# Layer 1: bias and maximum laid by one matmul through a selection of distance sums, and the two heads of a pair in step

## The diff under test

The order in which a step goes through its 49 key blocks becomes the plain order of the tokens. For a key block in another strip than the queries' (a far block), one matmul of 448 columns now lays the bias of all query blocks and minus the maximum together. Its stationary operand `sel` picks, for each key, one row of distance sums, and the row of its head; its moving operand `steps` holds shifted pieces of the bias line in rows 0 to 59 and the four rows of minus the maximum in rows 60 to 63. The one query block in the key block's own column, where `steps` is zero, gets its bias by two matmuls of 64 columns (`cen_hi`, `cen_lo`). Blocks of the queries' own strip keep the four full terms. The pieces in `steps` are built once in the table stage, kept in DRAM, and loaded strip by strip into four SBUF slots, together with copies of the rows of the maximum. The order of issue changes too: both units of a slot are laid, completed and closed in the same slot.

```diff
--- before.py
+++ after.py
+    sel = np.zeros((BT, 2, HG, BT))
+    for sign in range(2):
+        h = BW - 1 - kh if sign else kh
+        left, right = CLASSES - 1 - (h + kw), h + BW - 1 - kw
+        for r in range(PICK_AT):
+            sel[r, sign] = (shift[r] == (left if group[r] < 2 else right)) * 1.0
+        for j in range(HG):
+            sel[PICK_AT + j, sign, j] = 1.0
+    sel = np.concatenate([sel, sel]).reshape(128, 2 * HG * BT)
+    part = np.where(row < PICK_AT, group, 4)
+    line_mask = np.tile(part[:, None] == np.arange(4)[None, :], (2, 1)) * 1.0
...
+            lane = lambda t: list(t[:].ap)[0]
+            for k in range(2 * FAR_STRIPS):
+                d = k - FAR_STRIPS if k < FAR_STRIPS else k - FAR_STRIPS + 1
+                up = 1 if d > 0 else -1
+                for side, line_t, first in ((0, back_hi, 65 - 8 * d if d > 0 else 72 + 8 * d),
+                                            (NB, forth_hi, 8 * d + 56 - 55 if d > 0 else -8 * d + 56 - 62)):
+                    h_step = up if side == 0 else -up
+                    src = bass.AP(line_t[:].tensor, line_t[:].offset + first, [lane(line_t), [BW, NB - 1], [h_step, BW], [1, BW]])
+                    nc.vector.tensor_copy(block_rows(steps[:, k, side:side + NB - 1, :]), src).then_inc(step_built, 1)
...
-            if t < 21:
-                return [(t // 3, t % 3 * 2 + h) for h in range(2)]
-            if t < 24:
-                return [((t - 21) * 2 + h, NB - 1) for h in range(2)]
-            return [(NB - 1, NB - 1)] * 2
+            return [divmod(min(2 * t + h, NB * NB - 1), NB) for h in range(2)]
+
+        def far_strips(n):
+
+            return [kh for kh in range(NB) if kh != n % NB]
+
+        def last_pair(kh):
+
+            t = (kh * NB + NB - 1) // 2
+            return 2 * t + 1 if t < 24 else NP - 1
+
+        strip_done = lambda q: (q // FAR_STRIPS) * 98 + 2 * last_pair(far_strips(q // FAR_STRIPS)[q % FAR_STRIPS]) + 2
...
+            def load_steps(q):
+                n, slot = q // FAR_STRIPS, q % TS
+                d = far_strips(n)[q % FAR_STRIPS] - n % NB
+                t = scr["steps"][d + FAR_STRIPS if d < 0 else d + FAR_STRIPS - 1]
+                if q >= TS:
+                    sp.wait_ge(exp_ready, strip_done(q - TS))
+                for e in range(2):
+                    src = bass.AP(t.tensor, t.offset, [[NR * BT, PICK_AT], [BT, NB], [1, CH]])
+                    sp.dma_start(steps[e * BT:e * BT + PICK_AT, slot, :, :], src).then_inc(steps_in[slot], 16)
+
+            def load_rows(q):
+                n, slot = q // FAR_STRIPS, q % TS
+                sp.wait_ge(rows_copied, n + 1)
+                if q >= TS:
+                    sp.wait_ge(exp_ready, strip_done(q - TS))
+                for e in range(2):
+                    src = rows[n % 2][e * BT:e * BT + HG, :].unsqueeze(1).broadcast_to([HG, NB, CH])
+                    sp.dma_start(steps[e * BT + PICK_AT:e * BT + BT, slot, :, :], src).then_inc(steps_in[slot], 16)
...
-            def bias(unit, table, start):
+            def of_unit(unit):
+
                 n, i, e = unit // 98, unit // 2 % NP, unit % 2
-                kb = key_blocks(min(i // 2, 24))
-                if start:
-                    emptied(pe, unit)
-                halves(bank_of(unit), e, lambda part, h: id64[part, :],
-                       lambda part, h: table[part, n % NB - kb[h][0] + NB - 1, NB - 1 - kb[h][1]:2 * NB - 1 - kb[h][1], :], start)
+                return n, i, slice(e * BT, e * BT + BT), key_blocks(min(i // 2, 24)), heads_of(i)[e]
+
+            def term(unit, h, cols, lhs, rhs, start=False):
+
+                return nc.tensor.matmul(ps[h * BT:(h + 1) * BT, bank_of(unit), cols], lhs, rhs,
+                                        start=start, stop=True, skip_group_check=not start)
+
+            every = slice(0, CH)
+
+            def near_bias(unit, h, table, start):
+                n, i, part, kb, heads = of_unit(unit)
+                kw = kb[h][1]
+                return term(unit, h, every, id64[part, :], table[part, NB - 1 - kw:2 * NB - 1 - kw, :], start)
+
+            def lay(unit):
+
+                n, i, part, kb, heads = of_unit(unit)
+                emptied(pe, unit)
+                for h in range(2):
+                    kh, kw = kb[h]
+                    if kh == n % NB:
+                        near_bias(unit, h, w["mid_hi"], True)
+                        continue
+                    q = n * FAR_STRIPS + far_strips(n).index(kh)
+                    if unit % 2 == 0:
+                        pe.wait_ge(steps_in[q % TS], (q // TS + 1) * 64)
+                    term(unit, h, every, w["sel"][part, int(kh < n % NB), heads[h], :], steps[part, q % TS, NB - 1 - kw, :], True)
+
+            def rest(unit):
+
+                n, i, part, kb, heads = of_unit(unit)
+                for table in (w["cen_hi"], w["cen_lo"]):
+                    for h in range(2):
+                        kh, kw = kb[h]
+                        if kh != n % NB:
+                            term(unit, h, slice(kw * BT, kw * BT + BT), id64[part, :], table[part, n % NB - kh + NB - 1, :])
+                for h in range(2):
+                    if kb[h][0] == n % NB:
+                        near_bias(unit, h, w["mid_lo"], False)
+                for h in range(2):
+                    if kb[h][0] == n % NB:
+                        if unit % 2 == 0:
+                            pe.wait_ge(rows_copied, n + 1)
+                        term(unit, h, every, pick_row[part, heads[h], :], rows[n % 2][part, :])
 
             def query_key(unit):
-                n, i, e = unit // 98, unit // 2 % NP, unit % 2
-                kb, heads = key_blocks(min(i // 2, 24)), heads_of(i)[e]
-                halves(bank_of(unit), e,
-                       lambda part, h: ks[n // NB % NG][part, heads[h] // 2, token0(*kb[h]):token0(*kb[h]) + BT],
-                       lambda part, h: qs[n % XB][part, heads[h] // 2, :], False)
-
-            def maximum(unit):
-                n, i, e = unit // 98, unit // 2 % NP, unit % 2
-                heads = heads_of(i)[e]
-                if i == 0 and e == 0:
-                    pe.wait_ge(rows_copied, n + 1)
-                halves(bank_of(unit), e, lambda part, h: pick_row[part, heads[h], :],
-                       lambda part, h: rows[n % 2][part, :], False).then_inc(exp_ready, 1)
+                n, i, part, kb, heads = of_unit(unit)
+                for h in range(2):
+                    last = term(unit, h, every, ks[n // NB % NG][part, heads[h] // 2, token0(*kb[h]):token0(*kb[h]) + BT],
+                                qs[n % XB][part, heads[h] // 2, :])
+                last.then_inc(exp_ready, 1)
 
             def scores(ep, mp):
 
                 a_unit, b_unit = 2 * ep, 2 * ep + 1
-                bias(a_unit, w["high"], True)
-                if ep:
-                    query_key(b_unit - 2)
-                bias(a_unit, w["low"], False)
-                if ep:
-                    maximum(b_unit - 2)
+                lay(a_unit)
+                lay(b_unit)
+                rest(a_unit)
+                rest(b_unit)
                 query_key(a_unit)
                 if mp <= N * NP:
                     max_unit(2 * mp - 1)
-                maximum(a_unit)
-                bias(b_unit, w["high"], True)
                 if mp < N * NP:
                     max_unit(2 * mp)
-                bias(b_unit, w["low"], False)
+                query_key(b_unit)
...
-        w["high"], w["low"] = keep(whole, "high", [128, NR, NR, BT], F16), keep(whole, "low", [128, NR, NR, BT], F16)
+        w["mid_hi"], w["mid_lo"] = keep(whole, "mid_hi", [128, NR, BT], F16), keep(whole, "mid_lo", [128, NR, BT], F16)
+        w["cen_hi"], w["cen_lo"] = keep(whole, "cen_hi", [128, NR, BT], F16), keep(whole, "cen_lo", [128, NR, BT], F16)
+        w["last_bias"] = keep(whole, "last_bias", [128, NR, NB, BT], F16)
+        w["sel"] = keep(whole, "sel", [128, 2, HG, BT], F16)
```

More of the change, by code:

```diff
@@ L53 @@
 DIST = 59
+LINE = 128
+CLASSES = 2 * BW - 1
+PICK_AT = 4 * CLASSES
+FAR_STRIPS = NB - 1
 LN_EPS = 1e-5
@@ L82, in constants @@
     mirror = (np.arange(W)[:, None] == np.abs(np.arange(DIAG) - (W - 1))[None, :]) * 1.0
+    along = np.minimum(np.arange(LINE), DIST - 1)
+    both = np.concatenate([along, along[::-1]])
+    line_pick = (np.arange(DIST)[:, None] == both[None, :]) * 1.0
+    row = np.arange(BT)
+    shift, group = row % CLASSES, row // CLASSES
+    kh, kw = np.arange(BT) // BW, np.arange(BT) % BW
+    sel = np.zeros((BT, 2, HG, BT))
[9 more added lines that the diff above has]
+    line_mask = np.tile(part[:, None] == np.arange(4)[None, :], (2, 1)) * 1.0
     f = lambda a: np.ascontiguousarray(a, dtype=np.float32)
-    return {"dft_even": f(e), "dft_odd": f(o), "inv_t": f(inv), "flags": f(flags), "ident": f(ident),
```

(130 more changed lines are left out.)

1 line of the change is left out of this document (added).

## The program it belongs to

```python
dist = |h_q - h_k| + |w_q - w_k|
bias = spatial_bias[:, 0][dist]                 # indices past the end take the last entry
q, k, v = (x_seq @ w + b, split into 8 heads of 16)
scores = einsum('bhqd,bhkd->bhqk', q, k) / sqrt(16) + bias
attn = softmax(scores, axis=-1)
ctx  = einsum('bhqk,bhkd->bhqd', attn, v)
resid = ctx @ wo + bo + x_seq
out = (resid - mean) * rsqrt(var + 1e-5) * ln_gamma + ln_beta
```

## The kernel as it stood

| | |
|---|---|
| median of three runs | 10041.35 us |
| span of the profiled execution | 10044.2 us |
| TensorE busy | 9542.9 us (95%) |
| VectorE busy | 7183.2 us (72%) |
| ScalarE busy | 5664.3 us (56%) |
| GpSimd busy | 958.8 us (10%) |
| chain that ended last: L1025 (score and maximum matmuls), L1103 (weighing) | 52%, 23% of the span |
| granted TensorE clock from 1800 to 2000 us and from 5000 to 5200 us | 1.00 |
| DMA share and rate from 5000 to 5100 us | 0.05, 12 GB/s |

### One profiled run, no edit

The page is one execution under the profiler, slowest core; times in us unless marked ns, Lnnn a source line. Parts: engine busy times, 40 slices in busy tenths (PEclk is TensorE's granted clock), DMA queues, the critical chain, the costliest instruction groups (busy, mean ns, idle before and its releaser), DMA issues.

```text
span 10044.2 us, 345663 instructions
## 1 busy us (share of the span) xinstructions
PE 9542.9 (95%) x139439; PEld 4582.1 (46%) x139439; DVE 7183.2 (72%) x24597; ACT 5664.3 (56%) x11880; POOL 958.8 (10%) x849
## 2 busy tenths in 40 slices
PE   7878874999999999999999999999999999999998
PEld 4444442444444444444444444444444444444444
DVE  3555544777777777777777777777777777777774
ACT  1111111666666666666666666666666666666665
POOL 0221222001100110001000100011001000110001
PEclk8888885999999999999999999999999999999999
DMA  3333333001100110011000100011001100110000
GB/s 67 85 88 86 90 77 79 8 12 35 28 18 10 29 36 18 9 31 33 20 9 25 39 20 10 21 34 29 9 20 34 30 11 14 35 34 10 10 13 15
DMA packets 431034, 322.43 MB, mean 32 GB/s; under 512 B 61827, under 2 KB 422756, under 8 KB 428516
## 3 DMA queue, kind: packets, MB, share of 16 engines
q1 hardware_dynamic: 429024, 299.60, 12.0%
q10 hardware_dynamic: 448, 1.28, 0.1%
HBM read 195.53 MB, written 105.21 MB: 30 GB/s over the span
## 4 chain that ended last, share of the span: by engine, by line
PE 78%; ACT 2%; SPq 1%; issue 1%; DMA 1%; POOL 1%; DVE 0%; ACTq 0%; POOLq 0%; DVEq 0%
PE l_ps L1025 52%; PE l_ps L1103 23%; ACT p L1210 1%; PE l_ps L1118 1%; ACT near L1210 1%; PE l_ps L1134 1%; ACT rows L1202 1%; PE l_ps L1135 1%; PE l_ps L1121 0%; SPq L910 0%; SPq L849 0%; POOL res L997 0%; DMA stacks_scratch<-parts 0%; PE l_ps L1115 0%; SPq L856 0%
## 5 line engine op out<-in xcount | busy, mean ns | idle before, releaser
L1252 DVE CUSTOM_DVE_ANT_0 summed<-l_ps,pair_bias 128x448 f16<-128x448 f32 x9408 | 5375.7, 620 | 1753.3 <-PE l_ps L1025 1737.9
L1210 ACT ACTIVATE p<-l_ps 128x448 f32<-128x448 f32 x6401 | 3129.1, 543 | 1743.4 <-PE l_ps L1025 1738.1
L1025 PE MATMUL l_ps<-ks,qs 64*64 64x448 f16 x21952 | 3923.8, 354 | 26.4 <-DMA qs<-stacks_scratch 24.7
L1025 PE MATMUL l_ps<-high,id 64*64 64x448 f16 x21952 | 3924.4, 354 | 22.7 <-ACT p L1210 2.0
L1025 PE MATMUL l_ps<-qs,ks 64*64 64x448 f16 x21952 | 3920.3, 354 | 0.2 <-issue 0.2
L1025 PE MATMUL l_ps<-low,id 64*64 64x448 f16 x21952 | 3901.2, 352 | 0.4 <-issue 0.4
L1025 PE MATMUL l_ps<-rows,pick_row 64*64 64x448 f16 x21952 | 3871.2, 349 | 0.0
L1210 ACT ACTIVATE near<-l_ps 128x448 f32<-128x448 f32 x4575 | 2249.6, 543 | 881.5 <-PE l_ps L1025 878.9
L1025 PEld LDWEIGHTS l_ps<-high,id 64*64 64x64 f16 x21952 | 1203.9, 106 | 1447.4 <-issue 978.8
L1025 PEld LDWEIGHTS l_ps<-ks,qs 64*64 64x64 f16 x21952 | 1203.3, 106 | 870.5 <-DVE partial L1252 559.4
L1025 PEld LDWEIGHTS l_ps<-qs,ks 64*64 64x64 f16 x21952 | 1205.7, 106 | 394.1 <-issue 0.7
(11 more groups left out here) (151 smaller groups left out, 5435.5 us busy)
## 6 DMA issues: line engine op xcount, KB each, us to landing
stacks_scratch<-parts SPq DMA_DIRECT2D x448, 112.0 KB
x<-in_x SPq DMA_DIRECT2D x16, 1568.0 KB
ks<-stacks_scratch SPq DMA_DIRECT2D x32, 784.0 KB, 9.5
qs<-stacks_scratch SPq DMA_DIRECT2D x224, 112.0 KB, 2.8
recip<-inverse_scratch SPq DMA_DIRECT2D x448, 56.0 KB, 2.0
h_scratch<-x SPq DMA_DIRECT2D x8, 1568.0 KB
w_scratch<-x SPq DMA_DIRECT2D x8, 1568.0 KB
mh<-h_scratch SPq DMA_DIRECT2D x64, 196.0 KB
```

Of the source, the lines that this page charges most:

```text
L1025: last = nc.tensor.matmul(ps[h * BT:(h + 1) * BT, bank, 0:CH], lhs(part, h), rhs(part, h), start=start, stop=True, skip_group_check=not start)
L1210: nc.scalar.activation(p[unit % PB][:], ps[:, bank_of(unit), 0:CH], ACT.Exp).then_inc(exp_done, 1)
L1252: nc.vector.tensor_tensor_reduce(summed[unit % 2][:], ps[:, AB + unit % MAXIMA, 0:CH], bias.rearrange("p s t -> p (s t)"), 1.0, LOWEST, AL ...
```

## Measured

Change in run time: -1.1%.

The changed kernel takes 9936.92 us (median of four runs, 9935.29 to 9938.21) where the kernel before takes 10044.73 us (a median of four runs here too): a ratio of 0.9893, with a 95% interval from 0.9879 to 0.9907. It is faster by 1.1%, 108 us. The prediction said 9450 us with a range of 9000 to 9850.

What follows compares the result with a forecast made beforehand. TensorE was taken to bound the kernel, 1372 groups of 5.63 us (7724 us of the span). From 10044.73 us, about 700 us saved over 4704 far slots, less about 110 us given back, led to 9450 us, range 9000 to 9850.

Steps and rivals of the forecast that it cites:

- VectorE and ScalarE have room: Per 5.63 us TensorE group, VectorE was put at 4.4 us of work and ScalarE at 3.9 us, so neither would limit.
- About 110 us given back: Estimated loss: TensorE waits for ScalarE, as both heads hold banks from slot start and finish close together; slightly longer table stage.
- 0.25 us for the eight small matmuls of a far slot: Far slots: eight added 64-column matmuls cannot hide weight loads; row halves overlapping in part, all eight estimated at 0.25 us.
- instead of 0.85: Far slot's predicted time, down from 1.00 us: 0.60 us for 12 kept matmuls plus 0.25 us for eight small ones.
- The strongest way to the other side: Eight small matmuls run serially, 0.1 us each: far slot 1.4 us, kernel about 11900 us; chance of slower by over 0.2%: 0.10.
- Nothing for the strip loads: New strip loads, about 0.75 MB per strip, on nearly idle queues and asked for three strips ahead, were given no cost.
- The own strip: Key strip that is the query strip's own, one of seven: its slots keep their 20 matmuls, so no saving.

## Afterwards

### Why the prediction was wrong

**The main cause.** The kernel works in groups of four slots of score work and one weighing of two tiles, 1372 of them; in a far slot the keys are of another strip than the queries. The change takes more work from TensorE than predicted, and the kernel hardly gains, because VectorE's maximum pass takes over as the limit 0.1 us per group further on. TensorE's work for a group fell from 5.55 us (3.91 + 1.64, in the kernel before with VectorE's work halved) to an estimated 4 x 0.65 + 1.64 = 4.24 us. The period fell only from 5.63 to 5.53 us. VectorE needs 8 x 0.545 = 4.36 us of it for the eight units of its maximum pass, and 0.08 us for the last read, and then stands idle for 1.09 us. TensorE works through one queue in order: while it weighs two tiles for 1.64 us, lays the next bias and makes the next product, VectorE gets nothing new, and what the three PSUM banks of the maximum pass hold is used up before that (the number of banks was not varied). With VectorE's work halved the changed kernel took 9372 us instead of 9937, while the same edit gave the kernel before 147 us. With one tile weighed after every second slot it took 9639 us, while the same edit made the kernel before slower by 133 us. With only the two products of a slot moved to its two ends it took 9598 us, and the idle time and the period of a regular group both fell by 0.30 us; over the whole kernel TensorE's waits for ScalarE fell too, so this run alone does not give all of its 339 us to VectorE.

**"VectorE and ScalarE have room."** This is the step that failed. The prediction took VectorE's work per group (4.4 us), set it beside TensorE's period of 5.63 us and found room; by its own terms a far group would take 4 x 0.85 + 1.64 = 5.04 us, with room left still. The right number was VectorE's cycle: its work plus the time in which nobody can feed it. The trace of the kernel before showed it, in its timeline of VectorE, 5009.8 to 5018 us:

```profile
5012.24 0.62 DVE L1252 CUSTOM_DVE_ANT_0 summed<-l_ps,pair_bias 128x448 f16<-128x448 f32 x1 [1.31 <-PE l_ps L1025]
...
5016.61 0.08 DVE L1252 DVE_READ_ACCUMULATOR2_ANT partial<- 128x1 f32 x1
5017.88 0.62 DVE L1252 CUSTOM_DVE_ANT_0 summed<-l_ps,pair_bias 128x448 f16<-128x448 f32 x1 [1.19 <-PE l_ps L1025]
```

VectorE idled 1.19 us behind the double weighing, until TensorE had made a product. Eight units, the last read and this idle time, 4.36 + 0.08 + 1.19, are 5.63 us, the whole period: VectorE had no other idle time in it. TensorE's own work was 5.55 us. So both limits lay within 0.08 us of each other before the change. Most of that idle time is tied to the weighing and does not shrink when the score work does: it was still 1.09 us in the changed kernel, and 0.34 us when a weighing was 0.75 us shorter.

**About 110 us given back, for waits of TensorE for ScalarE and a longer table stage.** The term was mis-sized and put on the wrong engine. If TensorE's saving had come through, the period would be about 4.24 us; 5.53 - 4.24 = 1.29 us, times 1372 groups, is about 1770 us of waits (an estimate from above, which takes every group for a regular far one). ScalarE is only the second in line: with VectorE's work halved the period stopped at 4.97 us, with TensorE's score work waiting 1682 us for the exponentials (525 us in the changed kernel). The Trainium skill (TensorEngine Tiling (Array Packing), PSUM Bottleneck) warns that "After 4× TensorE speedup, PSUM copy may become bottleneck". This trace agrees, and already for a much smaller saving: TensorE's work per group fell by a quarter (5.55 to 4.24 us), and the limit became VectorE's pass over products in PSUM.

**0.25 us for the eight small matmuls of a far slot.** They take 0.06 us, and a far slot 0.65 us instead of 0.85. The prediction held that they cannot hide their weight loads. The mistake was to take durations (0.19 us for the matmul, 0.10 for the load) for prices: such matmuls started 0.03 us apart on each quarter of the array, and their loads, shown with 0.12 us, held none of them up longer. This error made the predicted gain too small, against the direction of the first one, so by luck the forecast is less far off than its main error alone would have put it: with 0.65 us for a far slot the same sum comes to about 8500 us. The strongest way to the other side, 0.1 us for each of them in a row, did not come about for the same reason.

**Nothing for the strip loads.** The term was left out because the queues were nearly idle. The loads cost 90 us: without them the kernel took 9847 us. TensorE's waits that they lengthen are those ahead of the transposes of the next image's rows, whose small loads SyncE issues in the same queue: 142.5 us with the strip loads, 50.8 us without. The loads of the queries (`qs`) landed 3.9 us after their issue, against 2.8 us in the kernel before and 2.7 us without the strip loads. Whether the small loads were held up in SyncE's queue or in the transfer itself was not taken apart.

**The own strip.** For keys of the queries' own strip the prediction left the four full terms at no change. Their groups take 5.85 us instead of 5.63 in the changed kernel's chain of waits (double weighings at 5057.41 and 5063.26 us). They are about one group in seven, so about 196 x 0.22 = 43 us (an estimate). Which part of the new order of issue causes this was not tried.

**The account.** Against the kernel before, the change would give 198 us without its loads (10045 to 9847), and the loads take 90 us back. That leaves the 108 us measured. The regular groups explain only a part of the 198 us: 6/7 x 1372 x 0.10 = 118 us, less the 43 us of the own strip, is about 75 us (an estimate). The other 120 us or so lie outside the regular groups and stay unexplained. What the in-step order did by itself, apart from the one-matmul bias, was not run.

### What to carry to other kernels

When one in-order engine feeds two others through a few PSUM banks, compare cycles and not busy times: for each fed engine its work per period plus the longest stretch in which the feeder does something else, less what the banks hold. Here that rule was exact for a shorter weighing (0.75 us less, and 0.75 us less idle time) and too hopeful for products moved apart (0.44 us worked out, 0.30 us measured). Take this from the timeline of the kernel before, where the idle time of a "free" engine behind a long burst is already written. When the feeder becomes faster, the order of its queue can be worth more than its work: here moving two products within a slot gave 339 us, three times the change itself.

### What the runs showed of the hardware that was not expected

- Matmuls of 64 rows, 64 columns of weights and 64 moving columns started 0.03 us apart on a quarter of the array, where those of 448 columns started 0.19 us apart (5000.14 and 5000.33 us in the kernel before): a seventh of the columns, about a seventh of the time. Their weight loads, shown with 0.11 to 0.12 us, did not add to it. The Trainium skill (TensorEngine Tiling (Array Packing), Instruction Overhead) speaks of an overhead of about 60 cycles per matmul, below which fewer columns bring nothing; a start every 0.03 us, at the upper clock level of 2.4 GHz (granted clock 0.99 from 2000 to 9200 us), is about 70 cycles, for 64 columns. That lies just above the floor that the page states, so it does not speak against it but cannot test it; no run here has fewer columns.
- Splitting a double weighing (1.64 us in the chain) in two single ones (0.89 us each) costs 0.14 us of TensorE's time. In the kernel before the four slots of score work took 0.05 us more as well (2 x 2.02 instead of 3.99 us), and the split cost 133 us in all.
